# One transformer stage on eight cores: fp32 row-tiled attention for pairs of heads, experts with stationary fp32 weights

### Which function is being tuned?

```python
x = x + tanh(g_xattn[0]) * xattn(layernorm(x), ctx, w_qkv, w_proj, b_proj)
x = x + tanh(g_ffn[0])   * moe(layernorm(x), gate_w, ws_in, vs_in, ws_out, e_win, e_vin, e_wout)
x = x + tanh(g_xattn[1]) * depool(layernorm(x), ctx, patch_lens, W_in, b_in, g_res, g_init)
x = x + tanh(g_ffn[1])   * bitnet_ffn(layernorm(x), W1, b1, W2, b2)   # ternary weights, 8-bit rows, gelu

def xattn(x, context, ...):        # x 112x256, 16 heads of 16; 375 context keys and 112 own keys
    q, k, v = split(x @ w_qkv.T)
    k, v = concat(context_k, k), concat(context_v, v)
    attn = softmax((q * 16 ** -0.5) @ k.T)
    return (attn @ v) @ w_proj.T + b_proj

def moe(x, ...):                   # 16 experts of 128 hidden, top 4, and a shared one of 256 hidden
    g = sigmoid(x @ gate_w.T)
    combine = top-4 of g, normalised by their sum
    h = silu(x @ e_win) * (x @ e_vin) * combine
    return silu(x @ ws_in) * (x @ vs_in) @ ws_out + sum_e h_e @ e_wout_e
```

### What was edited?

Attention: q and k are computed straight into strips of 32 partitions, four heads at a time, with 32 weight columns each (column tiles); nothing is split. A head's scores are one fp32 product of 16 rows by 487 columns in the row tile of its strip, sent for two heads after one another. Their maxima are taken two heads to an instruction, turned by one transpose for four heads, and added as a 17th row to the queries; then a second set of fp32 products, with 125 keys as the weights and 112 columns, computes the shifted scores already turned, and ACT takes the exponential of two heads at once. The transposes of the probabilities and their copies are gone; the row sums come from a column of ones beside the values. The first two layer norms take mean and variance with `bn_stats`, and apply the root before the transposes.

Experts: the weights are the stationary operand in fp32 (eight products of 112 columns to a block), so the hidden values come out turned and their transposes fall away, as do the splits on POOL and ACT. Each expert's down product goes to a bank of its own, and DVE scales it by the combine weight as it adds it to x. The rounding of the last block's weights moves from DVE to ACT, with one clip on DVE. The context keys are loaded once instead of three times.

```diff
-            def scores(n):
-                mm(scores_of(n)[0:T, 0:KEYS_EVEN], qst[0:ROWS, n // 2, n % 2, :], kst[0:ROWS, n // 2, :],
-                   start=True, stop=True).then_inc(s["s_pe"], 1)
-            def probs_t(n):
-                for c in range(NCH + 1):
-                    last = tr(bank(3 + n % 2)[0:CH, c * T:(c + 1) * T], probs[0:T, n % 4, c * CH:(c + 1) * CH],
-                              ident[0:T, 0:T])
+            def heads_of(g, which, at, first):
+                for k in range(2):
+                    for j in range(GH):
+                        last = mm(bank(at)[STRIP * j:STRIP * (j + 1), first:first + T],
+                                  wqk[:, half, column:column + STRIP], xT[:, k * T:(k + 1) * T],
+                                  start=k == 0, stop=k == 1)
+            def scores(g):
+                for pair in range(2):
+                    for j in (2 * pair, 2 * pair + 1):
+                        strip = slice(STRIP * j, STRIP * j + DH)
+                        last = mm(bank(first_bank(g) + j)[0:T, 0:KEYS], queries[strip, g, :], keys[strip, g, 0:KEYS],
+                                  start=True, stop=True)
+            def nm_t(g):
+                tr(bank(first_bank(g))[:, 0:T], nm[0:T, g, :, :].rearrange("t j r -> t (j r)"), ident[0:T, 0:T])\
+            def scores_t(g):
+                pe.wait_ge(s["shift_dve"], g + 1)
+                for pair in range(2):
+                    for c in range(NCH + 1):
+                        for j in (2 * pair, 2 * pair + 1):
+                            strip = slice(STRIP * j, STRIP * j + DH + 1)
+                            last = mm(bank(first_bank(g) + j)[0:CH, c * T:(c + 1) * T],
+                                      keys[strip, g, c * CH:(c + 1) * CH], shifted[strip, g, :], start=True, stop=True)
...
+            def exp(g):
+                for pair in range(2):
+                    a.activation(probsT[0:CH, g % 2, 2 * pair:2 * pair + 2, :], PS[0:CH, at:at + 2, 0:4 * T], ACT.Exp,
+                                 scale=DH ** -0.5).then_inc(s["exp_act"], 1)
+            def row_max(g):
+                for pair in range(2):
+                    v.tensor_reduce(nm[0:T, g, 2 * pair:2 * pair + 2, DH], PS[0:T, at:at + 2, 0:KEYS], AX.X, ALU.max,
+                                    negate=True).then_inc(s["max_dve"], 1)
...
             def up(b):
-                for i, (x_, w_) in enumerate(((x_high, w_part(b, 0)), (x_high, w_part(b, 1)), (x_low, w_part(b, 0)))):
-                    for k in range(2):
-                        last = mm(bank(b % 3)[0:T, :], x_[:, k * T:(k + 1) * T], w_[:, k * 512:(k + 1) * 512],
-                                  start=i == 0 and k == 0, stop=i == 2 and k == 1)
+                for i in range(4):
+                    into, e = divmod(i, 2)
+                    for k in range(2):
+                        at = k * 512 + e * 2 * HID + into * HID
+                        last = mm(bank(b % 3)[:, i * T:(i + 1) * T], ffn[:, b, at:at + HID], xT[:, k * T:(k + 1) * T],
+                                  start=k == 0, stop=k == 1)
-            def h_t(b):
-                for e in range(2):
-                    last = tr(bank(3 + b % 2)[:, e * T:(e + 1) * T], hsb[0:T, b % 2, e * HID:(e + 1) * HID],
-                              ident[0:T, 0:T])
             def down(b):
                 for e in range(2):
-                    last = mm(bank(5)[0:T, 0:D], hT[:, b % 2, e * T:(e + 1) * T],
+                    mine = mm(down_bank(b, e)[0:T, 0:D], hT[:, b % 2, e * T:(e + 1) * T],
                               ffn[:, b, 1024 + e * D:1024 + (e + 1) * D], ...)
...
+            for b in range(1, NB):
+                up(b)
+                down(b - 1)
...
+            def normalise(k):
+                link(v.bn_stats(moments[0:T, k, 0:6], xs[0:T, :]))
+                v.bn_aggr(moments[0:T, k, 6:8], moments[0:T, k, 0:6]).then_inc(s["stat_dve"], 1)
+                dve.wait_ge(s["root"], k + 1)
+                v.tensor_scalar(xc[0:T, 0:D], xs[0:T, :], moments[0:T, k, 6:7], rs[0:T, k, 1:2], ALU.subtract, ALU.mult)\
...
+            def add_on(b):
+                for e in range(2 if b else 1):
+                    v.scalar_tensor_tensor(out=xs[0:T, :], in0=down_bank(b, e)[0:T, 0:D], scalar=weight, in1=xs[0:T, :],
+                                           op0=ALU.mult, op1=ALU.add, accum_out=rsum[0:T, 2, 0:1] if end_ else None)\
...
-                    g.tensor_tensor(w_part(b, 1)[:, at], ffn[:, b, at], w_part(b, 0)[:, at].bitcast(F32), ALU.subtract)\
-                        .then_inc(s["w_split"], 1)
-                a.activation(w_part(b, 0), ffn[:, b, 0:UP], ACT.Copy).then_inc(s["w_hi"], 1)
+            def round_weights(piece):
+                a.activation(w_[:, cols], w_[:, cols], ACT.Identity, bias=magic[:, :], scale=wsc[:, 1, k:k + 1])\
+                a.activation(q_[:, cols], w_[:, cols], ACT.Identity, bias=minus_magic[:, :]).then_inc(s["int_act"], 1)
```

More of the change, by code:

```diff
@@ L108, in build_program @@
         ident = cst[:, C_ID:C_ID + 128]
-        mask = (cst[:, C_MA:C_MA + 1], cst[:, C_MB:C_MB + 1])
-        negp, mhalf, end, wrap, neg1 = (cst[:, c:c + 1] for c in (C_NEGP, C_HALF, C_END, C_WRAP, C_NEG1))
+        low_rows, one_row, negp, mhalf, end, wrap, neg1 = (
+            cst[:, c:c + 1] for c in (C_MASK, C_ONE, C_NEGP, C_HALF, C_END, C_WRAP, C_NEG1))
         tri = cst2[0:T, C2_TRI:C2_TRI + T]
         before = cst2[0:T, C2_BEF:C2_BEF + NE * NE]
+        select = cst2[:, C2_SEL:C2_SEL + 128]
         ones = sb("ones", [128, 128])
         onesb = sb("onesb", [128, 512], BF16)
+        magic = sb("magic", [128, 1])
         minus_magic = sb("minus_magic", [128, 1])
@@ L208, in build_program @@
[L208 to L211, removed]
+        h1 = sb("h1", [128, H4 + 1])
+        hf = sb("hf", [128, H4])
+        hqT = sb("hqT", [128, 8 * T], BF16)
+        in_x, in_cst, in_cst2, in_wv, in_k, in_v, in_proj, in_win, in_w1, in_w2, in_rows, in_lens, in_pat, in_gate = (
+            sem("in_" + n) for n in "x cst cst2 wv k v proj win w1 w2 rows lens pat gate".split())
@@ L212, in build_program @@
+        in_qk = [sem(f"in_qk{i}") for i in range(2)]
         in_ffn = [sem(f"in_ffn{i}") for i in range(NB)]
         y_out = sem("y_out")
[L214 to L220, removed]
@@ L236, in turned @@
[L236 to L254, removed]
@@ L256, in pt_done @@
-        def pt_done(n):
-            count = sum(by_act(i) == by_act(n) for i in range(n + 1))
-            return (s["pt_act"] if by_act(n) else s["pt_dve"], count)
+        names = ("sq_act xc mean_dve root xT_pe xT_out q_pe k_pe v_pe v_own q_dve q_act k_act pads wp_zero v_pad nm_zero "
+                 "s_pe max_dve nm_pe shift_dve st_pe exp_act av_pe sums_dve den_pe o_dve pj_pe tanh_g xb ends_dve "
+                 "bound_dve cnt_pe dist_act dist_dve e_act wdep_dve psq_pool u_dve dep_pe dep_dve stat_dve gt_pe th_act "
+                 "up_pe silu_act h_dve down_pe acc_dve abs_act ws_pe ws_dve round_act int_act clip_dve win_act win_pe "
+                 "win_dve win_ready winp_pe xf_dve xq_pe xq_dve w1_pe h1_dve gelu_act s2_dve hf_dve hq_pe hq_dve hq_act "
+                 "w2_pe y_dve step_dve step_pool").split()
@@ L342, in _ @@
-            pool.wait_ge(s["root"], 1)
-            pool.wait_ge(s["k_hi"], 2)
-            k_low(pairs_of(1))
+            pool.wait_ge(s["stat_dve"], 1)
+            root(0, moments[0:T, 0, 7:8])
+            g.memset(wproj[:, :, :], 0.0).then_inc(s["wp_zero"], 1)
+            g.memset(vst[:, :, :, :], 0.0).then_inc(s["pads"], 1)
+            pool.wait_ge(s["pads"], 4)
+            g.memset(vst[:, :, :, DH:DH + 1], 1.0).then_inc(s["pads"], 1)
             pool.wait_ge(in_v, 16)
@@ L411, in _ @@
             g.tensor_tensor(rs[0:T, 2, 2:3], rs[0:T, 2, 1:2], tg[0:T, 1:2], ALU.mult).then_inc(s["root"], 1)
-            root(3)
+            pool.wait_ge(s["sq_act"], 3)
+            link(g.tensor_scalar(rs[0:T, 3, 0:1], rsum[0:T, 3, 1:2], 1.0 / D, LN_EPS, ALU.mult, ALU.add))
+            g.tensor_tensor(rs[0:T, 3, 1:2], rs[0:T, 3, 0:1], mhalf[0:T, :], ALU.pow).then_inc(s["root"], 1)
         @block.scalar
@@ new lines, in _ @@
+            a.activation(tg[0:T, :], cst[0:T, C_G:C_G + 4], ACT.Tanh).then_inc(s["tanh_g"], 1)
+            act.wait_ge(s["k_pe"], 1)
+            key_out(keys[:, 0, S:KEYS], bank(3)[:, 0:T])
+            act.wait_ge(s["q_pe"], 2)
+            act.wait_ge(s["k_pe"], 2)
+            query_out(queries[:, 1, :], bank(4)[:, 0:T])
+            key_out(keys[:, 1, S:KEYS], bank(4)[:, T:2 * T])
+            act.wait_ge(s["q_pe"], 4)
+            query_out(queries[:, 2:4, :], bank(5)[:, 0:2 * T].rearrange("p (g t) -> p g t", g=2))
@@ new lines, in _ @@
+            exp(1)
+            act.wait_ge(in_win, 16)
+            for k in range(2):
+                at = slice(k * D, (k + 1) * D)
+                last = a.activation(win[:, at], win[:, at], ACT.Copy, scale=win[:, 2 * D + k:2 * D + k + 1])
```

(213 more changed lines are left out.)

727 lines of the change are left out of this document (197 added, 530 removed).

### What does the profiler show before the change?

One profiled execution on the slowest core, in us unless ns is written; L12 is line 12 of the kernel. 1 busy time (PEld: TensorE's weight loads), 2 busy tenths in 40 slices (PEclk: granted clock), 3 DMA queues, 4 the chain that ended last, 5 costly groups with the idle time before them and its releaser, 6 DMA issues.

```text
span 97.6 us, 1833 instructions; the slowest of 8 cores (95.4 to 97.6 us)
## 1 busy us (share of the span) xinstructions
PE 74.3 (76%) x458; PEld 50.6 (52%) x458; DVE 67.2 (69%) x153; ACT 47.6 (49%) x111; POOL 42.9 (44%) x62
## 2 busy tenths in 40 slices
PE   1950879697897959699980399992699987989960
PEld 0210758475584837574750277870577753434440
DVE  0306263799779597556799882799998946649750
ACT  1510644679798785699390386860302822205020
POOL 6230045488758993593897000899500001320000
PEclk9999999999999999999999859999669999999997
DMA  1999999999999999999960000000000000000001
GB/s 18 146 236 250 273 211 234 248 219 259 332 410 351 290 338 344 336 290 336 340 267 33 0 7 0 7 0 0 0 0 0 0 0 0 7 0 0 0 0 47
DMA packets 3865, 14.22 MB, mean 146 GB/s; under 512 B 576, under 2 KB 1168, under 8 KB 3488
## 3 DMA queue, kind: packets, MB, share of 16 engines
q1 hardware_dynamic: 3568, 13.78, 48.7%
q10 hardware_dynamic: 288, 0.33, 1.5%
HBM read 14.00 MB, written 0.11 MB: 145 GB/s over the span
## 4 chain that ended last, share of the span: by engine, by line
PE 39%; DVE 20%; issue 12%; ACT 10%; DMA 10%; POOL 2%; SPq 2%; POOLq 1%; DVEq 1%; ACTq 0%
DMA early<-wqkv 10%; PE banks L805 8%; PE banks L789 8%; DVE ranks L1069 6%; PE banks L660 4%; PE banks L706 4%; ACT probs L464 4%; DVE nm L919 3%; PE banks L681 3%; PE banks L610 2%; PE banks L798 2%; PE banks L617 2%; ACT L423 1%; DVE wsc L1087 1%; DVE above L1101 1%
## 5 line engine op out<-in xcount | busy, mean ns | idle before, releaser
L376 POOL TENSOR_TENSOR parts<-ffn_sb,parts 128x512 fp32r<-128x512 f32 x12 | 15.3, 1289 | 9.1 <-ACT parts L503 8.2
L706 PE MATMUL banks<-onesb 128*128 128x512 bf16 x50 | 14.5, 419 | 2.1 <-POOL ones L315 2.1
L660 PE MATMUL banks<-cst_sb,probs 112*125 112x112 f32 x64 | 10.3, 284 | 3.6 <-ACT probs L464 3.6
L660 PEld LDWEIGHTS banks<-cst_sb,probs 112*125 112x125 f32 x64 | 8.2, 188 | 6.2 <-issue 5.7
L919 DVE TENSOR_REDUCE nm<-banks 112x1 f32<-112x487 f32 x16 | 10.2, 656 | 1.6 <-PE banks L648 1.5
L563 ACT ACTIVATE shared_tail<-banks,rs 112x256 f32<-112x256 f32 x9 | 4.3, 474 | 14.5 <-DVE shared_tail L1041 7.3
L464 ACT ACTIVATE probs<-banks,nm 112x487 f32<-112x487 f32 x16 | 10.5, 669 | 0.7 <-DVE nm L919 0.7
L805 PE MATMUL banks<-ffn_sb,shared_tail 128*112 128x256 f32 x36 | 10.5, 422 | 0.5 <-ACT shared_tail L557 0.5
L798 PE MATMUL banks<-cst_sb,shared_tail 112*128 112x112 f32 x18 | 3.5, 279 | 7.1 <-DVE shared_tail L1041 7.1
L706 PEld LDWEIGHTS banks<-onesb 128*128 128x128 bf16 x50 | 5.1, 104 | 6.9 <-issue 3.2
L328 POOL TENSOR_TENSOR keys_queries<-early,keys_queries 32x750 fp32r<-32x750 f32 x3 | 5.1, 1712 | 7.4 <-ACT keys_queries L436 7.1
(11 more groups left out here) (173 smaller groups left out, 162.3 us busy)
## 6 DMA issues: line engine op xcount, KB each, us to landing
ffn_sb<-ffn SPq DMA_DIRECT2D x9, 768.0 KB, 22.8
early<-w SPq DMA_DIRECT2D x2, 1024.0 KB, 18.8
rows_sb<-rows SPq DMA_DIRECT2D x1, 897.8 KB, 19.0
early<-kctx SPq DMA_DIRECT2D x2, 281.2 KB, 8.9
early<-kctx SPq DMA_DIRECT2D x1, 562.5 KB, 13.4
early<-wqkv SPq DMA_DIRECT2D x2, 256.0 KB, 10.1
wproj_sb<-wproj SPq DMA_DIRECT2D x1, 512.0 KB, 20.6
vraw<-vctx SPq DMA_DIRECT2D x1, 384.0 KB, 11.4
```

What stands on the lines that cost most here:

```text
L376: g.tensor_tensor(w_part(b, 1)[:, at], ffn[:, b, at], w_part(b, 0)[:, at].bitcast(F32), ALU.subtract)\
L660: last = tr(bank(3 + n % 2)[0:CH, c * T:(c + 1) * T], probs[0:T, n % 4, c * CH:(c + 1) * CH], ident[0:T, 0:T])
L706: mm(bank(to), onesb[:, 0:128], onesb[:, :], start=True, stop=True)
```

### How long did it take before?

| | |
|---|---|
| time, median of 3 runs | 99.14 us (98.41 to 99.92) |
| profiled execution | 99.52 us, span of its slowest core 97.6 us |
| spans of the eight cores | 95.4 to 97.6 us |
| mean granted TensorE clock of the cores | 0.912 to 0.960 of full speed |
| busy in the span: PE, DVE, ACT, POOL | 74.3, 67.2, 47.6, 42.9 us |
| moved by DMA | 14.22 MB, the queues busy until about 46 us |
| last output product of attention to the end | from about 40.5 to 97.6 us |

### Did it help?

Run time went up by 31.8%.

The changed kernel takes 130.59 us (129.29 to 130.70, four runs) against 99.09 us before: 1.318 times as long, 95% interval 1.306 to 1.330. In some runs of a kernel some cores had a lower clock than in the others and took longer; ratios are taken from the runs without that.

A forecast was written before the change was run, and what follows sets the result against it. TensorE was taken to bound attention and most of the expert stage. Attention's end 41 + layer norm 3 + experts 31 + 0.7 + tail 16.8 = 92.5 us; with about 2 around the span, less slack, 93.5 us, range 86 to 101.

The forecast's parts named there:

- Attention starting "from about 10 us": Start of attention: 8 us for q, k, v and output plus 22 for the heads, from about 10 us, ending near 41.
- Attention on PE at 5.4 us for four heads, 22 for all: Attention's PE work per four heads: scores 1.65 us, turned scores 2.55, values 0.91, with the maxima's transposes 5.4; 22 for all.
- TensorE as the bound of attention: Attention: TensorE's work sets its length, 22 us for all heads and 8 for q, k, v and output.
- Row tiles that do not overlap: Attention's scores and turned scores: 4.2 us more per four heads, 17 in all, time 103 us; any slower result 0.18.
- The experts' stage: Experts: up estimated at 2.55 us, 3.4 a block with down, 31 us for nine; dearer on PE, but begins at once.
- The layer norm between attention and experts: Between attention and experts: 3 us, now with the root in series.
- The rank compare: Compare of the gate ranks, 5.38 us while POOL splits weights: well under 1 us with POOL silent.
- The reading of the kernel before: Kernel before: attention's last transpose at 40.47 us, expert stage ending at 80.80, then 16.8 us of tail.
- about as before: End of attention in the changed kernel: near 41 us, little different from the kernel before.

### Why was the prediction wrong?

The main cause of the 31.5 us is two things that the prediction did not count, both in attention. The context keys were loaded in four pieces of 17 partitions each, and these came at 24 GB/s: with the same bytes sent as 16 partitions and one, the kernel took 116.1 instead of 130.6 us. And TensorE worked through most of attention at 1.2 GHz instead of 2.4: with these loads and, besides, products that only keep it busy in the waits of attention (called the kernel kept busy below), the kernel took 105.95 us.

- **Attention starting "from about 10 us"** was the step that failed first. The products of q and k did start at 9.7 us. But PE then sat idle for 12.75 us on the keys, 398 KB, whose four loads took until 25.1 us. Each goes to `DH + 1` partitions, and the prediction let the scores follow at once without asking how such a load is shared out. The trace says it: from 5 to 15 us the mean DMA share was 0.05 to 0.07 of 16 engines, which is about one engine. The Trainium skill (DMA: Bandwidth & Descriptors, "Why a DMA increments its semaphore by 16 and not by 1") states that a load is shared by the largest number of engines, up to 16, that divides its slowest dimension, so that 127 partitions go to one engine. By that rule 17 also go to one, and the trace and the kernel with split loads agree: 93.8 KB onto 16 partitions landed in 5.4 us.
- **Attention on PE at 5.4 us for four heads, 22 for all,** took columns and loads at the rates of the kernel before, which were those of 2.4 GHz. In the changed kernel the 32 records of values took 1.70 us, not 0.91. In the kernel with split loads the first group's turned scores took 1.67 us at full rate, and the fourth group's 3.01. Summed over its chain between 21 and 62 us, PE's pieces are 27.7 us at the slow rate; half of it, 13.9 us, is the estimate of what the clock could give back. One core of the kernel kept busy held the clock throughout and brought attention from 48.8 to 36.4 us.
- **TensorE as the bound of attention**, so that the sum of its work is the stage, was wrong beyond the clock. At full clock PE needs less for attention than was predicted: four heads' scores, each in a row tile of its own, overlap to 1.09 us (1.65 forecast), the turned scores take 1.67 (2.55 forecast). But the work goes round between engines: scores, two maxima on DVE one after another (0.65, 0.44 between and 1.18 us), transpose, shift, turned scores, exponential, values. With the maximum left out the kernel kept busy fell by 4.2 us, and by 6.5 between the best core of each. Two reciprocals of PSUM tiles, 2.27 and 0.87 us, stand on the chain, where the kernel before inverted four columns in 0.17. Of this round the sum had only the products and transposes on PE, not what DVE and ACT do between them.
- **Row tiles that do not overlap**, the way given for a slower kernel at 103 us, is not what happened: a head's 487 columns at the rate of the down products are 0.83 us, four would be 3.3, and they took 1.09. The Trainium skill (TensorEngine Tiling (Array Packing), "Theoretical Speedup") gives up to 4 times for a dimension of at most 32; the trace has about 3.
- **The experts' stage** was forecast at 31 us and took 30.3, from the first up product (81.4 us) to the last addition (111.7), but by luck: two errors cancelled. A block takes 2.64 us on PE, 1.77 up and 0.87 down, not 3.4: a record with its own weight load came every 0.11 us, not every 0.16 as the transposes did. Nine are 23.8 us. Of the other 6.5 the first up product takes 1.3, as it ran at the lower clock (3.05 us instead of 1.77), and some 1.2 go to the gates' and other small products; the rest is waiting, on ACT's rounding (94.8 to 97.2 us) and for additions of 0.49 us that DVE makes one after another (109.4 to 111.7). With attention left as before, this half of the change took 94.4 us in its fastest run against 99.1: a gain of about 4.7.
- **The layer norm between attention and experts** was put at 3 us and took 5.1 (76.3 to 81.4); on the core that held its clock it took 4.4.
- **The rank compare** fell from 5.38 to 0.43 us, as foreseen, with POOL silent (0.00 us busy from 85 to 90 us). No run puts POOL's work back beside it.
- **The reading of the kernel before** was also off: the prediction has the end of attention at 40.47 us, the start of its last transpose, but on that core the last output product ended at 43.50. No term of the sum rests on it, but its "about as before" does: an end near 41 would have been a gain of some 2.5 us.

Together: loads 14.5 us, clock about 10.2 or more, what is left of attention some 11.5, less 4.7 from the experts, makes 31.5. The 11.5 is the remainder (105.95 - 99.1 + 4.7), and some 2 less if the experts' gain is taken by the median of its runs. Stage by stage the slowest core of the kernel kept busy says much the same: its first scores came 3.8 us earlier than before (12.9 against 16.7), its attention took 14.2 us longer (41.0 against 26.8), and the experts' stage was 4.2 us shorter (33.6 against 37.8). Of the remainder the maximum is shown (4 to 6.5); the reciprocals (3.1) and the 2.3 us that DVE lost beside POOL's clearing at the start are only read from the chain, and the fillers' own cost is not separated. What remains open is why the clock fell. In the kernel with split loads PE was busy 3.56 and 3.83 of 5 us before and while it fell, and in the kernel before the clock stayed up through stretches with 3.91 and 3.88 of 5. Whether it was the waits or the thin tiles of 16 or 17 rows that brought it down was not tried apart; filling the waits, with the tiles left, kept it up on one core of eight.

### What carries over to other kernels?

Look at the number of partitions of every load before its bytes: the same bytes took 14.5 us longer on 17 partitions than cut as 16 and one. When a change replaces dense products by small tiles with waits between them, price PE at both of its rates, and read the rate from a known product's duration. A sum of one engine's work forecasts a stage only if something else can fill that engine's waits; write down the round trip of one unit of work through all engines as well.

### What did the hardware show that was not expected?

- The record of the granted clock can be wrong for a core. On core 5 of the changed kernel it says 1.00 from 15 to 75 us, yet the product that makes v (line 437, four records of 256 columns) took 1.72 us there, as on core 7 with 0.50 (0.93 on the core of the kernel kept busy that held its clock), and both cores finished attention within 0.4 us of each other.

The windows of core 7 and of core 5 from 35 us (the granted clock is the third number from the end):

```profile
35.00:40.00 5.00, 4.21 (x31) 3.06 (x32) 1.53 (x3) 2.65 (x5) 0.74 (x2) 0.50 0.85 231
```

```profile
35.00:40.00 5.00, 4.21 (x32) 3.06 (x31) 2.40 (x4) 2.75 (x5) 0.00 (x0) 1.00 0.95 248
```

- On core 7 of the changed kernel the clock stayed at half from 35 to 80 us, although PE was busy 3.1 to 4.3 of every 5 us in all but one stretch (2.15).
- Beside POOL's clearing of memory, which only writes, a DVE instruction with one tensor input took 2.67 us instead of 0.42. The Trainium skill (SBUF — State Buffer, "Who interferes with whom") states that a DVE instruction in its two-port mode and a GpSimd one exclude each other for their whole length. The row agrees: the instruction began 0.16 us behind POOL's first clearing and ended 0.14 us after its second. That it is this mode, no run here shows, and none leaves the clearing out.
- A reciprocal from PSUM on DVE takes 6.7 ns a column (2.26 us for 336; 0.86 us for 112), where a copy from PSUM took 1.4 (0.62 us for 448).
